# Experts' rows gathered and added by indirect DMA, a block's last product deferred, one low half in eight made by GpSimd

## The chip, the core and the metric

The kernel runs on one core of a Trainium2 chip. The engines are PE (TensorE, the matrix products), DVE (VectorE), ACT (ScalarE), GpSimd (POOL in the profile) and SP (SyncE, which here only issues DMAs). The metric is the device time of one execution in microseconds; lower is better.

## What is computed

A cross-attention of 8 x 64 latents over 8 x 1601 media rows, a self-attention within each group of 64, and a feed-forward with one shared and eight routed experts. The last part is what matters here; T is 512 tokens, D 512, the hidden width 2048:

```python
x = x + xattn(ctx_1024, layernorm(x), mask, ...)
x = x + attn(layernorm(x))
# feed-forward on x_flat = layernorm(x), 512 x 512
shared = silu(x_flat @ shared_w1.T) @ shared_w2.T
gate_logits = x_flat @ gate_w.T
top_k_gates, top_k_idx = top_k(gate_logits, 2)
top_k_gates = softmax(top_k_gates, axis=1)
gates = zeros((T, 8)).at[arange(T)[:, None], top_k_idx].set(top_k_gates)
h = einsum('td,ehd->teh', x_flat, experts_w1)
expert_out = einsum('teh,edh->ted', silu(h), experts_w2)
selected = einsum('ted,te->td', expert_out, gates)
x = x + (shared + selected)
```

## The kernel before

All products run in float16 with each operand split in two: a high half (the rounded value) and a low half (what is left), and three matmuls per product (L1367 to L1369, in `product`). The first part of the program (attention over the media rows, to about 721 us) isn't touched. The second, `second_half`, runs the self-attention, the shared expert (four quarters j of its hidden width, `hidden(j)` and `output(j)`, all 512 tokens at once) and then the routed experts.

Each of the nine weight sets comes in eight pieces of 1 MB (k = 0 for w1, 1 for w2, times four quarters j). SP loads a piece in float32 into a staging buffer `wst`, of which there are four, two for each k; ACT makes its high half (`high`, 128 x 2048, one instruction), DVE its low half (`low`, four instructions of 128 x 512), both into `weights_split`, which holds two sets. A load into a staging buffer waits until high and low of the piece that it replaces are done. The pieces of the expert after the next set in use are made during the first block of an expert (`next_weights`), in an order written out by hand between the steps of that block.

A routed expert works on blocks of 128 of its tokens. `all_blocks` reads from a table how many tokens expert e has, runs block 0, and, if there are more than 128, a loop over k = 1 to 3 with a block for each further 128. For this input there are eleven blocks: three experts have two, five have one. A block does, in this order:

- GpSimd (L1055 to L1062) makes `sel`, a one-hot selection matrix, one block ahead.
- PE gathers the block's rows with 32 matmuls against `sel` (L1487), transposes `sel` (L1491) and gathers the gates (L1494). Then it adds the block before to the output sum: `scatter`, eight matmuls of 512 columns (L1452) with the transposed selection into four PSUM banks, which hold the sum of all experts throughout.
- ACT and DVE copy the gathered rows (`xb` high and low); PE computes `b_hidden(j)` and, one quarter behind, `b_output(j)` into p_y; ACT applies silu and makes the hidden's high half, DVE its low half.
- At the end ACT and DVE split the block's y, times the gate, into `yb` high and low (`y_high`, `y_low`), for the next scatter.

The places of PE's order that matter are:

```python
            scatter(n, False)
            pe.wait_ge(s_xl, n + 1)
            b_hidden(0)
            for j in range(1, NJ):
                b_hidden(j)
                b_output(j - 1)
            b_output(NJ - 1)
```

After the last block there is a final scatter, DVE adds the residual to each bank (L1361) and SP stores the four parts (L1033).

## Time and profile before

| | us |
|---|---|
| median of three runs | 1159.07 (1154.56 to 1161.02) |
| the profiled execution | 1160.0 |
| its span in the profile | 1158.0 |
| first part, to the start of the second half | 721 |
| self-attention, routing and shared expert | 721 to 844 |
| eleven blocks of routed experts | 844.3 to 1150.3, 306.0 together |
| end: last y, scatter, residual, stores | 1150.3 to 1158.0 |

The profile gives for each engine the time in which it was busy, the idle time ahead of its instructions and what ended it, and the granted clock of PE (PEclk, 1.00 is full speed). A matmul of 512 columns occupies PE for 0.22 us at full clock; its row says 0.38, since matmuls overlap. "issue" is time in which an engine waited for nothing that the profile shows.

### The profile page before, as it was taken

How to read it: one execution, taken by the hardware profiler on the slowest of the kernel's cores; microseconds unless marked ns; L12 is line 12 of the kernel's file. 1: busy time of each engine (PE TensorE's matmuls, PEld its weight loads, DVE VectorE, ACT ScalarE, POOL GpSimd, SP SyncE). 2: the span in 40 equal slices, each digit the busy share in tenths (PEclk: the TensorE clock that was granted, in tenths of full speed). 3: DMA queues.
4: the chain of work that ended last, by engine and by line, in shares of the span. 5: the costliest groups of instructions: out<-in, count | busy, mean ns of one | idle time of the engine just before them, and what ended most of it. 6: DMA issues, size and time to landing. Idle time of an engine off the chain costs nothing. (4 is left out here: it accounts for less than half of the span.)

```text
span 1158.0 us, 23096 instructions
## 1 busy us (share of the span) xinstructions
PE 1071.5 (93%) x8948; PEld 735.5 (64%) x8948; DVE 795.3 (69%) x1631; ACT 543.7 (47%) x691; POOL 413.7 (36%) x749
## 2 busy tenths in 40 slices
PE   5569999999999999999999988799998899989997
PEld 3335685775866857758668566454466576766765
DVE  6733895977968959779599461667877647287272
ACT  3422543535635535356354331434676547277362
POOL 3731373672745736727557240000121111111100
PEclk9889999999999999999999998989999899998999
DMA  6361245345363454453634331423677645276141
GB/s 243 101 180 32 60 122 177 111 119 174 115 209 88 120 180 115 120 182 106 208 95 123 93 105 47 170 70 150 243 288 272 228 173 211 83 280 236 70 147 38
DMA packets 75595, 170.35 MB, mean 147 GB/s; under 512 B 20630, under 2 KB 41110, under 8 KB 66262
## 3 DMA queue, kind: packets, MB, share of 16 engines
q1 hardware_dynamic: 43248, 113.77, 28.2%
q0 software_dynamic: 18672, 28.62, 9.4%
q10 hardware_dynamic: 13558, 26.34, 6.7%
q8 instruction: 80, 1.31, 0.5%
q14 instruction: 37, 0.30, 0.1%
HBM read 110.98 MB, written 1.05 MB: 97 GB/s over the span
## 5 line engine op out<-in xcount | busy, mean ns | idle before, releaser
L716 PE MATMUL p_u<-probs_t,media_slots 128*128 128x256 f16 (+1 forms) x832 | 225.9, 272 | 10.6 <-DMA probs_t<-probs_turned 9.7
L718 PE MATMUL p_u<-probs_t,media_slots 128*128 128x256 f16 (+1 forms) x832 | 226.2, 272 | 0.0
L717 PE MATMUL p_u<-probs_t,media_slots 128*128 128x256 f16 (+1 forms) x832 | 225.8, 271 | 0.0
L1175 DVE SCALAR_TENSOR_TENSOR weights_split<-w_f,weights_split 128x512 f16<-128x512 f32 x288 | 178.4, 686 | 24.1 <-ACT weights_split L1072 23.6
L716 PE MATMUL p_sim<-media_cols,q_keyspace 128*128 128x384 f16 (+1 forms) x512 | 174.3, 340 | 8.9 <-DMA media_cols<-probs 8.9
L717 PE MATMUL p_sim<-media_cols,q_keyspace 128*128 128x384 f16 (+1 forms) x512 | 174.2, 340 | 0.0
L718 PE MATMUL p_sim<-media_cols,q_keyspace 128*128 128x384 f16 (+1 forms) x512 | 172.6, 337 | 0.0
L1072 ACT ACTIVATE weights_split<-w_f 128x2048 f16<-128x2048 f32 x72 | 135.0, 1899 | 20.7 <-DMA w_f<-w 11.7
L547 DVE CUSTOM_DVE_ANT_0 probs<-p_sim,mask_bias 128x384 f32<-128x384 f32 (+1 forms) x128 | 72.3, 585 | 99.9 <-PE p_sim L718 98.4
L207 POOL DMA_DIRECT2D media_cols<-probs x256 | 125.8, 499 | 38.5 <-DVE probs L533 33.8
L323 ACT ACTIVATE media_slots<-media_slots,residual 128x512 f16<-128x512 f32 x104 | 88.8, 873 | 97.3 <-DVE media_slots L496 97.0
L323 ACT ACTIVATE probs_pairs<-probs,residual 128x1728 f16<-128x1728 f32 x64 | 78.5, 1294 | 96.8 <-DVE residual L562 96.8
L220 POOL DMA_DIRECT2D probs_t<-residual x128 | 63.4, 503 | 165.1 <-DVE residual L575 142.5
L1367 PE MATMUL p_bank<-block_x_hi,weights_split 128*128 128x128 f16 x704 | 119.8, 219 | 0.0
L1368 PE MATMUL p_bank<-block_x_lo,weights_split 128*128 128x128 f16 x704 | 119.8, 219 | 0.0
L1369 PE MATMUL p_bank<-block_x_hi,weights_split 128*128 128x128 f16 x704 | 119.7, 219 | 0.0
L1055 POOL TENSOR_TENSOR pool_spare<-minus_half 128x1 f32<-128x1 f32 x11 | 5.9, 538 | 298.1 <-PE p_bank L1494 217.6
L716 PEld LDWEIGHTS p_u<-probs_t,media_slots 128*128 128x128 f16 (+1 forms) x832 | 80.7, 97 | 24.8 <-issue 12.1
L220 POOL DMA_DIRECT2D probs_t<-probs_turned x128 | 62.6, 497 | 89.4 <-DVE probs_turned L575 82.9
L718 PEld LDWEIGHTS p_u<-probs_t,media_slots 128*128 128x128 f16 (+1 forms) x832 | 80.5, 97 | 12.1
L717 PEld LDWEIGHTS p_u<-probs_t,media_slots 128*128 128x128 f16 (+1 forms) x832 | 80.4, 97 | 11.9
L496 DVE SCALAR_TENSOR_TENSOR media_slots<-media_slots,residual 128x512 f16<-128x512 f32 x104 | 80.7, 775 | 0.7 <-ACT media_slots L323 0.3
(255 smaller groups left out, 2258.7 us busy)
## 6 DMA issues: line engine op xcount, KB each, us to landing
w_f<-w SPq DMA_DIRECT2D x72, 1024.0 KB, 5.2
media_slots<-ctx ACTq DMA_DIRECT2D x12, 1536.0 KB, 7.1
media_cols<-probs SPq DMA_DIRECT2D x192, 48.0 KB, 2.2
media_cols<-probs POOLq DMA_DIRECT2D x192, 48.0 KB, 1.9
probs_t<-residual SPq DMA_DIRECT2D x128, 56.0 KB, 2.4
probs_t<-residual POOLq DMA_DIRECT2D x128, 56.0 KB, 2.1
probs_t<-probs_turned SPq DMA_DIRECT2D x128, 56.0 KB, 2.4
probs_t<-probs_turned POOLq DMA_DIRECT2D x128, 56.0 KB, 2.1
```

The lines of the kernel that those rows point to most:

```text
L207: queue.dma_start(xT[Q * c:Q * c + Q, a, k:k + n, :, :].rearrange("p k t j -> p k (t j)"), turned(g)[Q * a:Q * a + Q, c, :, :, :].rearrang ...
L220: queue.dma_start(pT[t // 2][Q * c:Q * c + Q, t % 2, a, :, :], pturn[t % 2][Q * a:Q * a + Q, c, :, :]).then_inc(ready[t], ONE_DMA)
L323: return act.activation(out_, in_, ACT.Copy, scale=scale)
L496: return dve.scalar_tensor_tensor(out_, in_, scale, hi, ALU.mult, ALU.subtract)
L716: pe.matmul(out_, lhs[0], rhs[0], start=first, stop=False)
L717: pe.matmul(out_, lhs[0], rhs[1], start=False, stop=False)
L718: return pe.matmul(out_, lhs[1], rhs[0], start=False, stop=last)
L1072: return act.activation(out_, in_, ACT.Copy, scale=scale)
L1175: last = dve.scalar_tensor_tensor(lo[:, t, :], wst[k][j % 2][:, t, :], WEIGHT_SCALE, hi[:, t, :], ALU.mult, ALU.subtract)
L1367: pe.matmul(out_, lhs[0], rhs[0], start=first, stop=False)
L1368: pe.matmul(out_, lhs[0], rhs[1], start=False, stop=False)
L1369: return pe.matmul(out_, lhs[1], rhs[0], start=False, stop=last)
```

## The change

The gather and the scatter leave PE. At routing time, DVE computes for each token and expert its place in the expert's list, and PE, with one-hot matrices (made by DVE for expert 0 and by GpSimd for the others) and 32 small matmuls (L1556 of the new program), turns that into a table: for each block, 128 token numbers and their gates. The places of a list that no chosen token takes are filled with tokens that did not choose the expert, with gate 0. The split rows of the normalised x are stored to a DRAM tensor `ffn_rows` (512 x 1024 float16). For a block, GpSimd issues an indirect DMA that gathers 128 rows of `ffn_rows` into `xg`, PE transposes them in eight matmuls, and ACT and DVE copy them to `xb`. The result y is one float32 tile `yb`, made by ACT alone; GpSimd adds it to the rows of the output in DRAM with an indirect DMA that accumulates. The output first gets the residual plus the shared expert, 1 MB, stored by GpSimd in block 0. Each add waits until the one before has landed.

The last b_output of a block runs behind the transposes of the next one (`last_output`). The staging buffers are six in place of four from set 2 on, the two more being the space of `heads_t` and `wout_split`. And the low half of piece (j=0, k=1) of sets 2 to 8 is made by GpSimd in two instructions of 128 x 2048, in the block in which DVE made it before.

The diff, cut to its core:

```diff
+    ffn_rows = nc.dram_tensor("ffn_rows", (TOK, 2 * D), F16, kind="Internal").ap()
...
+    wst = [sb(f"w_f32_{i}", [P, 4, HC], F32)[:] for i in range(4)]
+    wst += [b[:].rearrange("p h t d -> p (h t d)").bitcast(F32).rearrange("p (t c) -> p t c", t=4) for b in (headsT, woutb)]
+    onehot = woutb[:].rearrange("p h t d -> p (h t d)").rearrange("p (e t s) -> p e t s", e=E, t=TT)
...
+    def staging(s, j, k):
...
+        q = 2 * NJ * (s - 2) + 2 * j + k
+        r = q % len(wst)
+        return r, (4 if r < 4 else 0) + q // len(wst) + 1
+    def replaced(s, j, k):
...
+        q = 2 * NJ * (s - 2) + 2 * j + k
+        if q < len(wst):
+            return (1, 2 + q % 2, q // 2) if q < 4 else None
+        q -= len(wst)
+        return 2 + q // (2 * NJ), q % (2 * NJ) // 2, q % 2
+    def by_pool(s, j, k):
+        return s >= 2 and (j, k) == (0, 1)
+    def low_ready(eng, s, j, k):
+        if by_pool(s, j, k):
+            eng.wait_ge(s_wlp, 2 * (s - 1))
+        elif k == 0 or s < 2:
+            eng.wait_ge(s_wlo[k], NJ * s + j + 1)
+        else:
+            eng.wait_ge(s_wlo[k], NJ * 2 + (NJ - 1) * (s - 2) + j)
...
-        with sp.Fori(1, NSETS) as s:
+        for s in range(NSETS):
             for j in range(NJ):
-                load(s, j, False)
...
+                for k, w in enumerate((w1, w2)):
+                    if s > 0 or j >= 2:
+                        before_it = replaced(s, j, k)
+                        if before_it is not None:
+                            ps, pj, pk = before_it
+                            sp.wait_ge(s_wh[pk], NJ * ps + pj + 1)
+                            low_ready(sp, ps, pj, pk)
+                        elif staging(s, j, k)[0] == 4:
+                            sp.wait_ge(s_xr, 32)
+                        else:
+                            sp.wait_ge(s_tm, 2)
+                    sp.dma_start(wst[staging(s, j, k)[0]], w[s, j]).then_inc(s_wl[staging(s, j, k)[0]], 16)
...
+        for h, ready in enumerate((s_r3h, s_r3l)):
+            pool.wait_ge(ready, TT)
+            pool.dma_start(ffn_rows[:, h * D:(h + 1) * D].rearrange("(t p) d -> p t d", p=P), x3r[h]).then_inc(s_xr, 16)
+        def onehots(experts):
+            for e in experts:
+                for i in range(TT):
+                    last = pool.tensor_scalar(onehot[:, e, i, :], iota[:, 0:P], row_of[:, i, e:e + 1], None, ALU.is_equal)
+            last.then_inc(s_oh, 1)
+        def rows_to_gather(col, n):
+            pool.tensor_copy(gather_at[:], token_at[:, col]).then_inc(s_at, 1)
+            pool.wait_ge(s_at, n + 1)
+            pool.tensor_tensor(spare[:, 0:1], half[:, 0:1], half[:, 0:1], ALU.add)
+            pool.indirect_dma_start(xg[:], None, ffn_rows, bass.IndirectOffsetOnAxis(ap=gather_at[:, 0:1], axis=0)).then_inc(s_ga, 16)
+        def slots_of(col):
+            pool.tensor_copy(slot_gate[:], gate_at[:, col])
+            pool.tensor_copy(add_at[:], token_at[:, col]).then_inc(s_gs, 1)
+        def add_rows(n):
+            pool.wait_ge(s_yr, n)
+            pool.wait_ge(s_gs, n)
+            pool.wait_ge(s_add, n * 16)
+            pool.tensor_tensor(spare[:, 1:2], half[:, 0:1], half[:, 0:1], ALU.add)
+            pool.indirect_dma_start(out_rows, bass.IndirectOffsetOnAxis(ap=add_at[:, 0:1], axis=0), yb[:], None, compute_op=ALU.add).then_inc(s_add, 16)
+        def low(s, j, k, parity, chunk):
+            hi, lo = split_weights(parity, chunk, k)
+            pool.wait_ge(s_wh[k], NJ * s + j + 1)
+            w = wst[staging(s, j, k)[0]]
+            pool.tensor_scalar(w, w, WEIGHT_SCALE, None, ALU.mult).then_inc(s_wlp, 1)
+            pool.wait_ge(s_wlp, 2 * (s - 2) + 1)
+            pool.tensor_tensor(lo, w, hi, ALU.subtract).then_inc(s_wlp, 1)
...
+        pool.wait_ge(s_pos, ROW_OF)
+        onehots(range(1, 4))
+        pool.wait_ge(s_tab, 1)
+        pool.wait_ge(s_xr, 32)
+        rows_to_gather(slice(0, 1), 0)
+        onehots(range(4, E))
         def block_(e, k, n, parity, prefetch):
...
-            pool.tensor_tensor(slot_now[:], slot[:, :, experts].rearrange("p t o -> p (t o)"),
-                               block_start[:, ks].broadcast_to((P, TT)), ALU.subtract).then_inc(s_sn, 1)
-            pool.wait_ge(s_sn, n + 1)
-            pool.tensor_tensor(spare[:], half[:, 0:1], half[:, 0:1], ALU.add)
-            pool.tensor_copy(gnow[:], gsplit[:, :, experts, :].rearrange("p t o h -> p t (o h)"))
-            for i in range(TT):
-                last = pool.tensor_scalar(sel[:, i, :], iota[:, 0:P], slot_now[:, i:i + 1], None, ALU.is_equal)
-            last.then_inc(s_sel, 1)
-        pool.wait_ge(s_iota, 2)
-        all_blocks(pool, block_)
+            col = slice(e * KB + k, e * KB + k + 1) if isinstance(k, int) else bass.ds(k + e * KB, 1)
+            if e == 0 and isinstance(k, int):
+                pool.wait_ge(s_ye, TT)
+                pool.dma_start(out_rows.rearrange("(t p) d -> p t d", p=P), x2[:]).then_inc(s_add, 16)
+            else:
+                if e == 1:
+                    pool.wait_ge(s_tab, 2)
+                pool.wait_ge(s_tr, n)
+                pool.tensor_tensor(spare[:, 2:3], half[:, 0:1], half[:, 0:1], ALU.add)
+                rows_to_gather(col, n)
+                add_rows(n)
+                pool.wait_ge(s_add, n * 16 + 16)
+                pool.tensor_tensor(spare[:, 3:4], half[:, 0:1], half[:, 0:1], ALU.add)
+            slots_of(col)
+            if prefetch:
+                low(e + 2, 0, 1, 1 - parity, 0)
+        total = all_blocks(pool, block_)
+        add_rows(total)
+        pool.wait_ge(s_add, total * 16 + 16)
...
-        def y_high(n):
-            act.wait_ge(s_by, n + 1)
-            act.wait_ge(s_gs, n + 1)
-            copy(yb[0][:], p_y[:], gslot[:, 0:1]).then_inc(s_yh, 1)
+        def block_y(n):
+            act.wait_ge(s_by, n)
+            act.wait_ge(s_gs, n)
+            act.wait_ge(s_add, n * 16)
+            copy(yb[:], p_y[:], slot_gate[:, 0:1]).then_inc(s_yr, 1)
...
-            y_high(n)
-            act.wait_ge(s_gp, n * 2 + 1)
-            copy(xb[0][:], pb[4][:].rearrange("p (t q) -> p t q", q=P)).then_inc(s_xh, 1)
+            act.wait_ge(s_tr, n + 1)
+            copy(xb[0][:], p_x[0].rearrange("p (t q) -> p t q", q=P)).then_inc(s_xh, 1)
             next_weights(0)
-            act.wait_ge(s_gs, n + 2)
-            act.wait_ge(s_sc, n + 1)
-            copy(selT[:], p_selT).then_inc(s_stc, 1)
+            if not (e == 0 and isinstance(k, int)):
+                block_y(n)
...
-            y_low(n)
-            dve.wait_ge(s_xh, n + 1)
-            dve.wait_ge(s_gp, n * 2 + 2)
-            dve.tensor_copy(xb[1][:], pb[5][:].rearrange("p (t q) -> p t q", q=P)).then_inc(s_xl, 1)
-            dve.wait_ge(s_tr, n + 2)
-            dve.wait_ge(s_yl, n + 1)
-            dve.tensor_copy(gslot[:], p_gate).then_inc(s_gs, 1)
+            dve.wait_ge(s_tr, n + 1)
+            dve.tensor_copy(xb[1][:], p_x[1].rearrange("p (t q) -> p t q", q=P)).then_inc(s_xl, 1)
+            if e == 0 and isinstance(k, int):
+                for i in range(TT):
+                    dve.wait_ge(s_yp, (NJ - 1) * TT + i + 1)
+                    dve.scalar_tensor_tensor(x2[:, i, :], pb[i][:], UNSCALE, x2[:, i, :], ALU.mult, ALU.add).then_inc(s_ye, 1)
+                slot_table(1, slice(KB, E * KB))
             next_weights(0)
...
+        def slot_table(experts):
+            for e in experts:
+                for i in range(TT):
+                    last = pe.matmul(p_t[:, TABLE + e * KB * 3:TABLE + (e + 1) * KB * 3], onehot[:, e, i, :],
+                                     entries[:, i, e, :, :].rearrange("p k c -> p (k c)"), start=i == 0, stop=i == TT - 1)
+            last.then_inc(s_tm, 1)
+        def rows_transposed(n):
+            pe.wait_ge(s_ga, n * 16 + 16)
+            for h in range(2):
+                for dt in range(DT):
+                    last = pe.transpose(p_x[h][:, dt * P:(dt + 1) * P], xg[:, h * D + dt * P:h * D + (dt + 1) * P], ident16[:])
+            last.then_inc(s_tr, 1)
...
+        slot_table(range(0, 1))
         output(2)
...
+        pe.wait_ge(s_hf, HT * NJ)
+        rows_transposed(0)
         output(NJ - 1)
-        def scatter(n, final):
-            pe.wait_ge(s_yl, n + 1)
-            for i in range(TT):
-                for h in range(2):
-                    last = pe.matmul(pb[i][:], selT[:, i * P:(i + 1) * P], yb[h][:], start=False, stop=final and h == 1)
-                if final:
-                    last.then_inc(s_yp, 1)
-            if not final:
-                last.then_inc(s_sc, 1)
+        pe.wait_ge(s_oh, 2)
+        pe.wait_ge(s_tab, 1)
+        slot_table(range(1, E))
+        def last_output(e, parity, n):
+            low_ready(pe, e + 1, NJ - 1, 1)
+            pe.wait_ge(s_bl, n * NJ)
+            w = split_weights(parity, NJ - 1, 1)
+            for ht in range(HT):
+                last = product(p_y[:], [v[:, NJ - 1, ht * P:(ht + 1) * P] for v in bT], [v[:, ht, :] for v in w], False, ht == HT - 1)
+            last.then_inc(s_by, 1)
...
+                if j == 0 and not first:
+                    pe.wait_ge(s_yr, n)
                 pe.wait_ge(s_bl, n * NJ + (j + 1))
                 w = split_weights(parity, j, 1)
                 for ht in range(HT):
-                    last = product(p_y[:], [v[:, j, ht * P:(ht + 1) * P] for v in bT], [v[:, ht, :] for v in w],
-                                   j == 0 and ht == 0, j == NJ - 1 and ht == HT - 1)
-                if j == NJ - 1:
-                    last.then_inc(s_by, 1)
-            pe.wait_ge(s_sel, n + 1)
-            for h in range(2):
-                for dt in range(DT):
-                    for i in range(TT):
-                        last = pe.matmul(pb[4 + h][:, dt * P:(dt + 1) * P], x3r[h][:, i, dt * P:(dt + 1) * P], sel[:, i, :],
-                                         start=i == 0, stop=i == TT - 1)
-                last.then_inc(s_gp, 1)
-            for i in range(TT):
-                pe.transpose(p_selT[:, i * P:(i + 1) * P], sel[:, i, :], ident16[:])
-            for i in range(TT):
-                for h in range(2):
-                    last = pe.matmul(p_gate, sel[:, i, :], gnow[:, i, h:h + 1], start=i == 0 and h == 0, stop=i == TT - 1 and h == 1)
-            last.then_inc(s_tr, 1)
-            scatter(n, False)
+                    product(p_y[:], [v[:, j, ht * P:(ht + 1) * P] for v in bT], [v[:, ht, :] for v in w], j == 0 and ht == 0, False)
+            first = e == 0 and isinstance(k, int)
+            if not first:
+                pe.wait_ge(s_bf, n * NJ)
+                rows_transposed(n)
+                if isinstance(k, int):
+                    last_output(e - 1, 1 - parity, n)
+                else:
+                    last_output(e, parity, n)
...
-            b_output(NJ - 1)
         total = all_blocks(pe, block_)
-        scatter(total, True)
+        last_output(E - 1, 1 - (E - 1) % 2, total)
```

On PE before, from one expert's last product of a block (`weights_split,block_hidden_*`, L1367 to L1369) over the branch to the next block; `selection` is `sel`, `selection_t` its transpose, `heads_t` the rows of x:

```order
L1369 MATMUL p_bank<-weights_split,block_hidden_lo 128x512
L1003 COMPARE_AND_BRANCH
L1004 UNCONDITIONAL_BRANCH
L1004 ISA
L1005 COMPARE_AND_BRANCH
L1483 ISA
L1487 MATMUL p_bank<-selection,heads_t_hi 128x128 [waits selection_ready]
L1487 MATMUL p_bank<-selection,heads_t_hi 128x128 x15
L1487 MATMUL p_bank<-selection,heads_t_lo 128x128 x16
L1491 MATMUL p_bank<-ident_f,selection 128x128 x4
L1494 MATMUL p_bank<-gates_now,selection 128x1 x8
L1452 MATMUL p_bank<-block_y_hi,selection_t 128x512 [waits block_y_lo_ready]
```

On PE after, the same place (`block_rows` is `xg`, the gathered rows; L1479 to L1481 are `product`):

```order
L1045 COMPARE_AND_BRANCH
L1046 UNCONDITIONAL_BRANCH
L1046 ISA
L1047 COMPARE_AND_BRANCH
L1611 ISA
L1561 ISA [waits block_hidden_ready]
L1564 MATMUL p_bank<-ident_f,block_rows 128x128 [waits block_rows_gathered]
L1564 MATMUL p_bank<-ident_f,block_rows 128x128 x7
L1479 MATMUL p_bank<-weights_split,block_hidden_hi 128x512 [waits block_hidden_lo_ready,w2_lo_ready]
L1480 MATMUL p_bank<-weights_split,block_hidden_hi 128x512
L1481 MATMUL p_bank<-weights_split,block_hidden_lo 128x512
...
L1479 MATMUL p_bank<-block_x_hi,weights_split 128x128 [waits block_x_lo_ready,block_x_hi_ready]
```

The gather, the gate products and the scatter are gone from PE; eight transposes have come, and the last product of the block before, twelve matmuls, now stands behind them, ahead of the first use of `block_x_lo`.

On GpSimd before, one block:

```order
L1055 TENSOR_TENSOR pool_spare<-minus_half 128x1 [waits selection_transposed]
L1056 TENSOR_TENSOR slot_now<-slot,block_start 128x4
L1059 TENSOR_TENSOR pool_spare<-minus_half 128x1 [waits slot_now_ready]
L1060 COPY gates_now<-gates_split 128x8
L1062 TENSOR_SCALAR selection<-iota,slot_now 128x128 x4
```

On GpSimd after, the first block of expert 2 (counted from 0), from its gather on:

```order
L1102 TENSOR_TENSOR pool_spare<-minus_half 128x1 [waits gather_rows_ready]
L1103 DMA block_rows<-ffn_rows,gather_rows 128x1024
L1112 REGISTER_ALU [waits slot_gate_ready,block_y_ready]
L1113 TENSOR_TENSOR pool_spare<-minus_half 128x1 [waits rows_added]
L1114 DMA out<-block_y,add_rows 512x512
L1144 REGISTER_ALU
L1145 TENSOR_TENSOR pool_spare<-minus_half 128x1 [waits rows_added]
L1106 COPY slot_gate<-gate_at_slot 128x1
L1107 COPY add_rows<-token_at_slot 128x1
L1120 TENSOR_SCALAR wout_split<-wout_split 128x2048 [waits w2_hi_ready]
L1122 TENSOR_TENSOR weights_split<-wout_split,weights_split 128x2048 [waits w2_first_scaled_then_lo]
L1045 COMPARE_AND_BRANCH
```

GpSimd now has two DMAs and three waits in a block ahead of the two 2048-column instructions, and the next gather stands behind these.

On SP after, the loads around the eighth piece of set 3 (`w2_first_scaled_then_lo` is GpSimd's semaphore):

```order
L1072 DMA w_f_2<-w 128x2048 [waits w1_lo_ready,w1_hi_ready]
L1072 DMA w_f_3<-w 128x2048 [waits w2_first_scaled_then_lo,w2_hi_ready]
L1072 DMA heads_t<-w 128x2048 [waits w1_lo_ready,w1_hi_ready]
L1072 DMA wout_split<-w 128x2048 [waits w2_lo_ready,w2_hi_ready]
L1072 DMA w_f_0<-w 128x2048 [waits w1_lo_ready,w1_hi_ready]
L1072 DMA w_f_1<-w 128x2048 [waits w2_lo_ready,w2_hi_ready]
```

The second of these rows, the load of the eighth piece of set 3, takes the buffer of that set's second piece and so waits for GpSimd's low half; the loads of set 4 stand behind it.

## Rows read from the trace of the kernel before

**Rows 1.** Page, part 1: busy us, share of the span, instructions.

```profile
PE 1071.5 (93%) x8948; PEld 735.5 (64%) x8948; DVE 795.3 (69%) x1631; ACT 543.7 (47%) x691; POOL 413.7 (36%) x749
```

**Rows 2.** Windows, the eleven blocks: us, busy by engine (instructions), PEclk, DMA share, GB/s.

```profile
844.26:873.29 29.03, 25.36 (x294) 18.31 (x292) 23.69 (x39) 21.19 (x19) 4.56 (x8) 1.00 0.75 267
873.29:904.33 31.04, 26.93 (x292) 19.27 (x293) 23.48 (x39) 21.08 (x19) 4.92 (x8) 0.95 0.76 280
904.33:934.02 29.69, 27.91 (x294) 19.78 (x295) 21.03 (x36) 20.39 (x18) 4.68 (x8) 0.89 0.69 247
934.02:959.60 25.58, 25.24 (x293) 18.28 (x292) 5.82 (x10) 6.91 (x12) 2.99 (x8) 1.00 0.23 84
959.60:985.20 25.60, 25.21 (x293) 18.43 (x294) 21.80 (x36) 20.96 (x19) 4.56 (x8) 1.00 0.68 247
985.20:1011.11 25.91, 25.32 (x293) 18.36 (x292) 6.08 (x11) 6.98 (x12) 2.99 (x8) 1.00 0.22 83
1011.11:1040.27 29.16, 25.36 (x292) 18.32 (x293) 24.43 (x40) 21.58 (x20) 4.56 (x8) 1.00 0.72 251
1040.27:1069.90 29.63, 27.87 (x293) 19.70 (x294) 20.93 (x36) 20.39 (x18) 4.68 (x8) 0.88 0.69 252
1069.90:1095.56 25.66, 25.33 (x294) 18.39 (x292) 5.91 (x11) 6.90 (x12) 2.99 (x8) 1.00 0.23 84
1095.56:1123.46 27.90, 25.36 (x292) 18.26 (x293) 23.94 (x40) 21.66 (x20) 4.56 (x8) 1.00 0.45 153
1123.46:1150.28 26.82, 26.81 (x292) 19.93 (x292) 4.03 (x7) 6.10 (x10) 0.00 (x0) 0.94 0.01 2
```

**Rows 3.** Chain of waits, three places: start us, us, what.

```profile
...
900.54 3.79 issue
...
959.60 1.96 PE p_bank L1487 x32
961.56 0.22 PE p_bank L1491 x4
961.97 1.75 PE p_bank L1452 x8
...
1150.31 0.70 ACT block_y_hi L1072
```

**Rows 4.** Timeline, DVE, ACT and GpSimd: start us, us, engine, instruction [idle before].

```profile
814.01 7.31 DVE L1175 SCALAR_TENSOR_TENSOR weights_split<-w_f,weights_split 128x512 f16<-128x512 f32 x12 [7.81 <-ACT weights_split L1072]
...
840.57 0.74 DVE L1327 SCALAR_TENSOR_TENSOR block_y_lo<-p_bank,slot_gate,block_y_hi 128x512 f16<-128x512 f32 x1
...
845.36 0.60 ACT L1072 ACTIVATE block_x_hi<-p_bank 128x512 f16<-128x512 f32 x1 [6.70 <-PE p_bank L1487]
845.85 1.90 ACT L1072 ACTIVATE weights_split<-w_f 128x2048 f16<-128x2048 f32 x1
...
847.42 3.92 POOL L1062 TENSOR_SCALAR selection<-iota,slot_now 128x128 f16<-128x128 f32 x4
...
876.82 2.50 DVE L1175 SCALAR_TENSOR_TENSOR weights_split<-w_f,weights_split 128x512 f16<-128x512 f32 x4 [0.25 <-ACT weights_split L1072]
```

**Rows 5.** Line L1062 of GpSimd: duration in ns min/median/max, start times.

```profile
L1062 POOL TENSOR_SCALAR selection<-iota,slot_now x44: 596/605/1572, 839.5 to 1102.0; 128x128 f16<-128x128 f32 x44
```

**Rows 6.** Groups by form, GpSimd: count, busy us, mean ns, idle before.

```profile
L288 POOL TENSOR_SCALAR q_now_lo<-heads_t_lo,head_of_row 128x256 f16<-128x256 f16 x14 | 12.7, 912 | 0.0
...
L277 POOL MEMSET mask_u<- 128x1664 uint8 x1 | 1.5, 1475 | 0.0
...
L261 POOL DMA_DIRECT2D probs_t<-gamma_media x1 | 0.8, 812 | 0.8 <-POOLq L1516 0.8
```

**Rows 7.** DMA issues: tile, queue, count, KB each, median us to landing.

```profile
w_f<-w SPq DMA_DIRECT2D x72, 1024.0 KB, 5.2
...
out<-residual SPq DMA_DIRECT2D x4, 256.0 KB, 2.2
probs_t<-gamma_media POOLq DMA_DIRECT2D x1, 256.0 KB, 6.8
```

More of the change, by code:

```diff
@@ L70, in perceiver_kernel @@
         xres = keep("residual", [P, TT, D], F32)
[L71 to L72 removed]
+        headsT = keep("heads_t", [P, 2, NT, TOK], F16)
+        woutb = keep("wout_split", [P, 2, DT, D], F16)
+        oT, wo = ([b[:, h] for h in range(2)] for b in (headsT, woutb))
         gw = [keep("gate_w_hi", [P, DT, E], F16), keep("gate_w_lo", [P, DT, E], F16)]
@@ L873, in second_half @@
     E = gw[0].shape[2]
-    assert NJ == 4 and NSETS == E + 1 and E % 2 == 0 and TOK % P == 0
+    KB = TOK // P
+    assert NJ == 4 and NSETS == E + 1 and E % 2 == 0 and TOK % P == 0 and KB == TT
+    oT, wo = ([b[:, h] for h in range(2)] for b in (headsT, woutb))
+    out_rows = out.rearrange("b n d -> (b n) d")
+    ffn_rows = nc.dram_tensor("ffn_rows", (TOK, 2 * D), F16, kind="Internal").ap()
     def sb(name, shape, dt):
@@ L972, in second_half @@
     s_cnt = sem("counts_ready")
-    s_wl = [[sem(f"w{k + 1}_loaded{i}") for i in range(2)] for k in range(2)]
+    s_wl = [sem(f"w_loaded{i}") for i in range(len(wst))]
+    s_wlp = sem("w2_first_scaled_then_lo")
     s_wh = [sem(f"w{k + 1}_hi_ready") for k in range(2)]
@@ new lines, in _ @@
+        dve.wait_ge(s_pos, 1)
+        dve.tensor_tensor(place_step[1], place_step[0], earlier, ALU.subtract).then_inc(s_pos, 1)
+        dve.wait_ge(s_pos, 2)
+        dve.tensor_tensor(place_step[2], earlier, place_step[1], ALU.subtract).then_inc(s_pos, 1)
+        dve.wait_ge(s_pos, 3)
+        dve.tensor_tensor(place_step[3], place_step[2], chosen[:], ALU.mult).then_inc(s_pos, 1)
+        dve.wait_ge(s_pos, 4)
+        dve.tensor_tensor(place_of[:], place_step[1], place_step[3], ALU.add).then_inc(s_pos, 1)
@@ new lines, in _ @@
+        dve.wait_ge(s_pos, 5)
+        for k in range(2):
+            dve.tensor_scalar(at_least[:, k, :, :], place_of[:], (k + 1) * P - 0.5, None, ALU.is_gt)
+        dve.tensor_scalar(in_block[:, :, :, 3], place_of[:], 3 * P - 0.5, None, ALU.is_gt).then_inc(s_pos, 1)
+        dve.wait_ge(s_pos, 6)
+        dve.scalar_tensor_tensor(place_step[0], at_least[:, 0, :, :], -float(P), place_of[:], ALU.mult, ALU.add)
+        dve.tensor_scalar(in_block[:, :, :, 0], at_least[:, 0, :, :], -1.0, 1.0, ALU.mult, ALU.add)
@@ new lines, in _ @@
+        per_block = in_block.rearrange("p t e k -> p (t e) k")
+        for c, what in enumerate((token[:].rearrange("p t (e o) -> p (t e) o", o=1), gsplit[:, :, :, 0:1].rearrange("p t e o -> p (t e) o"),
+                                  gsplit[:, :, :, 1:2].rearrange("p t e o -> p (t e) o"))):
+            dve.tensor_tensor(entries[:, :, :, :, c].rearrange("p t e k -> p (t e) k"), per_block, what.broadcast_to((P, TT * E, KB)), ALU.mult)
+        dve.wait_ge(s_pos, ROW_OF)
+        for i in range(TT):
+            last = dve.tensor_scalar(onehot[:, 0, i, :], iota[:, 0:P], row_of[:, i, 0:1], None, ALU.is_equal)
@@ L1301, in _ @@
+        last.then_inc(s_pos, 1)
         dve.wait_ge(s_rt, 4)
-        dve.tensor_scalar(slot[:], rank1[:], -1.0, None, ALU.add).then_inc(s_rt, 1)
-        counts = p_t[0:1, TT * E:(TT + 1) * E]
-        dve.tensor_copy(table[0:1, 0:E], counts)
-        dve.tensor_scalar(run[:, 3, PAD:], counts, P + 0.5, 1.0, ALU.is_gt, ALU.add).then_inc(s_rt, 1)
+        dve.tensor_copy(table[0:1, 0:E], counts[:])
+        dve.tensor_scalar(run[:, 3, PAD:], counts[:], P + 0.5, 1.0, ALU.is_gt, ALU.add).then_inc(s_rt, 1)
```

147 lines of the change are left out of this document (74 added, 73 removed).

## Prediction

> **What bounds the kernel now.** I read the busy totals first: PE is busy for 93% of the span, and no other engine comes near [rows 1]. The change lies behind 844 us, so I then cut that end into its eleven blocks, at each block's first gather product [rows 2]. See there that PE's busy time hardly differs between blocks (25.2 to 27.9 us) and that a block lasts 25.6 to 31.0. Seven of them make the next expert's weights (all but the fourth, sixth, ninth and eleventh): DVE is busy for 21 to 24 us in these and for 4 to 6 in the others, yet the fifth, which makes weights, lasts 25.60 like the fourth, which doesn't. So PE sets the time of a block, and DVE, ACT and the weight loads stand just behind it. What is over 25.6 comes in two forms: up to 3.8 us of "issue" ahead of four of the first gather products [rows 3], and a granted clock of 0.88 to 0.95 in the blocks after such a pause, that is PE at the lower of its two levels, 1.2 GHz, for a part of them [rows 2]. Both belong to the end of an expert that has one block, where all engines jump over the code of its further blocks. The change keeps this jump, so I keep these losses in full. The chain of waits of a block without them shows what the change removes [rows 3].
>
> **The products that go.** Gather 1.96 us, four transposes and eight gate products, then scatter 1.75: from 959.60 to 963.72, 4.12 us in each block [rows 3]. In their place stand eight transposes of rows that a DMA has gathered: four take 0.22 [rows 3], so 0.44. That leaves 3.7 us in each of 11 blocks, 40.7 in all. Taken from the lengths in [rows 2] (306.0 together), the blocks become 265.3, and the seven that make weights 176.2 of that, 21.9 to 27.3 each. The deferral itself, the last product behind the next block's transposes, adds no product. b_output(2) already covers the last hidden low: PE is busy for 25.24 of the fourth block's 25.58 us [rows 2]. So I count nothing for it; the other way it costs nothing either, as the product stands ahead of work that does not need it.
>
> **DVE and ACT.** DVE loses in such a block one weight piece, 2.5 us as four instructions of 0.6, and block_y_lo and the gate copy, 0.74 and, with one column, some 0.1 [rows 4]: 23.7 becomes 20.3. ACT trades selection_t for nothing and keeps its y: 21.2 becomes 20.6. Both stay under 21.9. Without one piece less, DVE would need 22.8, and be the bound of the fifth block by 0.9.
>
> **GpSimd becomes a chain.** Before, it needed 4.6 us in a block. Now, in order: gather n, wait for y, add n, wait until that has landed, two small copies, then the low half of piece 1, and only behind this the gather for the next block (the order of GpSimd after the change, in the section on it). SP's queue is in it too: the load of piece 7 replaces piece 1 in its buffer and waits for GpSimd's low, and all later loads are queued behind. ACT makes piece 7's high ahead of the next block's xb. I follow it from T, PE's first transpose of a block: transposes 0.44; last product, twelve of 0.22 (the scatter's eight take 1.75), 2.6; y on ACT 0.7; a small instruction of GpSimd 0.2; the issue of the add 0.8 (as that of a 256 KB load); its landing between 2.2 (256 KB stored at the end) and 6.8 (256 KB issued by GpSimd at the start), I take the middle 4.5, since no accumulating or indirect transfer is in this trace and weight loads run beside it; copies and semaphores 0.6. That is 9.8 [rows 3, 6, 7]. Then two instructions of 2048 elements. GpSimd's TENSOR_SCALAR takes 0.60 us for 128 elements and 0.91 for 256, 2.5 ns per element, so 5.4 each, 10.8; beside a burst of DVE four of the short ones took 3.92, 0.98 each, 0.4 more, so 11.6 [rows 4 to 6]. Then the load 5.2, ACT's high 1.9, xb high 0.6 and xb low 0.7 (as block_y_lo, the same shape) [rows 4, 7]: 29.8 behind T. The next block needs xb 3.05 behind its own T. So a weight-making block can't be shorter than **26.7 us**. The other path, low and then gather n+1 (9.8 + 11.6 + 0.2 + 0.8 + 4.5 = 26.9 to the next T), gives about the same. Against the seven lengths less 3.7, 26.7 adds 1.4, 0, 0.7, 4.8, 1.2, 0.8 and 2.5: 11.4 us is given back.
>
> Its bounds: the cheapest row of GpSimd, a memset of 1664 columns in 1.48 us, is 0.9 ns per element, 3.6 us for both instructions [rows 6]; with the short landing the chain is under 17 us and adds nothing. At the dearest, each element goes like the slowest short instruction, 1.57 in place of 0.60, which makes the two 28 us and the floor over 40 [rows 5]. I take the middle price, since rows show it for the same operation at two sizes [rows 5, 6].
>
> The Trainium skill (GPSIMD Engine Reference, § 3.1) measured a two-input tensor_tensor of 2048 fp32 columns on GpSimd at 4.5 us. By it the floor would be an estimated 0.9 lower; no run here has shown it yet.
>
> **The rest.** The weight loads: DMA's share is 0.75 of the first block [rows 2], 21.8 us at full use; some 0.75 MB more of gathered and added rows at the 356 GB/s that 267 at 0.75 makes is 2.1, 23.9 in all, under 26.7. Two more staging buffers cost nothing and let the loads run ahead while an expert's second block makes no weights. Routing: some 22 small DVE instructions of 0.15 to 0.25 more, about 5.5 us, fall into a stretch where DVE then waited for 7.8 [rows 4]: nothing. GpSimd's last 16 one-hots start at about 828, 9.7 us if undisturbed, 15.7 at the mean beside DVE; PE wants them at 845. Nothing then, up to 8 late if all take 1.57. PE gets 32 products with 12 columns, 0.055 each, 1.8, and loses two worth 0.25: **+1.5**. End: from PE's last product of the last block to the end of the span were 7.7 us. Now y 0.7, small instruction 0.2, issue 0.8, landing 4.5, end 0.6: 6.8, say **-1.0** (between -3.2 and +1.4) [rows 3, 6, 7]. The first half is untouched.
>
> **Sum.** -40.7 + 11.4 + 1.5 - 1.0 = -28.8. From the profiled execution's 1160.0 that is 1131.2; this lies 0.9 above the median of the three runs, 1159.1, so I give **1130.3**.
>
> **Rivals.** First, *PE stays the bound*: GpSimd is quick and the add lands early, nothing is given back, -40.2: 1119. For it speaks that GpSimd's memset is much cheaper than its tensor_scalar [rows 6].
>
> Second, *GpSimd's chain is dear, and the kernel slower*. The place is the low of piece 1 in the seven blocks. The gain is gone where the floor is 176.2 + 40.2 over seven, 30.9, which is where the two instructions take 15.8 us in place of 11.6, or the add and they together 4.2 more. If both stretch as the four instructions did (0.98 over 0.605, 1.62), they take 17.5, the floor is 32.6, 52.0 us is given back, and the time is 1159.1 + 11.8: 1171. For it: DVE runs two-input instructions nearly without break. Against: the short instructions wait for a turn once each, and a long one may wait no oftener.
>
> Third, *DVE is held while GpSimd reads*. In [rows 4, 5] GpSimd's instructions wait beside DVE's and hardly slow them, but these read only 128 elements. If a long one holds DVE for its whole 5.4, DVE has 20.3 + 10.8 = 31.1 us in each of the seven, 41.5 given back: 1160, no change. The Trainium skill (SBUF — State Buffer, § Who interferes with whom) states this as its rule: a GpSimd instruction that reads SBUF and a DVE one with two SBUF inputs exclude each other, the first to start keeping the shared port to its end. The delays of up to 1.0 us on GpSimd's side in these rows agree; that DVE is held as long, no row shows.
>
> That the change doesn't do what it says I exclude: PE's order has the products gone.
>
> **How the numbers follow.** Forecast 0.46, PE the bound 0.22, DVE held 0.15 (a third of it faster, half unchanged, the rest slower), GpSimd dear 0.17. The range leaves out the dear case and reaches from the quick one with the cheapest end (1116) to DVE held (1162). 0.5% (5.8 us) is about what a measurement can tell. Faster 0.73, same 0.08, slower 0.19.
>
> **What would show it.** PE's busy sum per block falls by 3.7 to some 21.5. Weight-making blocks last about 26.7, the others 22. GpSimd's two long instructions take 5 to 6 us each; the add lands in 4 to 5. DVE's instructions for the weights keep 0.68; if they grow to several us, the third case holds. The load of the eighth piece starts as GpSimd's low ends. It is wrong if GpSimd's long instructions take over 8 us each, if PE waits for a gather for over 4 us in these blocks, or if the "issue" pauses spread to further blocks.

## The result, and the profile after

The changed kernel took **1207.36 us** (1205.13 to 1214.39), the kernel before 1160.05 (1154.56 to 1161.9) in the same rounds: ratio 1.043, interval 1.037 to 1.048. It is slower by 47 us where 29 less were forecast. PE (TensorE), DVE (VectorE), ACT (ScalarE), POOL (GpSimd) and SP (SyncE) stand for the engines below, as in the profile. The profiled execution spans 1204.5 us. The page, part 1:

```profile
PE 1044.9 (87%) x8486; PEld 709.7 (59%) x8486; DVE 822.3 (68%) x1604; ACT 537.0 (45%) x679; POOL 533.4 (44%) x803
```

Against [rows 1], PE has 462 instructions fewer, but only 27 us less work. DVE lost 27 instructions and is busy for 27 us more. Now the windows by block, from PE's first transpose of a block to that of the next (columns as in [rows 2]); the second block of the eleven to the fifth, and the last:

```profile
875.25:909.42 34.17, 25.64 (x248) 16.95 (x249) 29.30 (x37) 20.59 (x18) 16.57 (x11) 0.85 0.57 205
909.42:949.69 40.27, 23.38 (x248) 16.45 (x249) 26.35 (x33) 20.59 (x18) 19.68 (x11) 0.80 0.54 207
949.69:973.68 23.99, 23.75 (x248) 16.57 (x249) 4.27 (x7) 6.19 (x10) 4.27 (x9) 0.91 0.58 222
973.68:1011.97 38.29, 21.70 (x248) 15.77 (x248) 26.18 (x32) 20.59 (x18) 21.21 (x11) 0.82 0.31 108
...
1166.53:1195.40 28.87, 27.30 (x260) 17.89 (x260) 4.27 (x7) 6.19 (x10) 2.79 (x5) 0.90 0.08 11
```

Three of the four blocks that make no weights take 24, near the forecast 22; the last takes 28.87, since its own last product falls into its window as well (260 instructions of PE in place of 248). The six weight-making blocks with such a window take 33 to 40, where 26.7 was forecast, and no engine is busy for more than 30 of it: a chain. PE's granted clock, near 1.00 in most of [rows 2], is 0.80 to 0.91 in these windows, so even its own products take longer after the waits (0.43 us each and not 0.22 at the start of the block below). The chain of waits through the third block:

```profile
909.42 0.97 PE p_bank L1564 x8
...
914.42 0.69 ACT block_y L1158
...
916.32 8.86 DMA out<-block_y,add_rows
925.25 5.84 POOL pool_spare L1145
931.35 5.34 POOL wout_split L1120
937.32 3.87 issue
941.19 0.64 POOL pool_spare L1141
942.37 7.27 DMA block_rows<-ffn_rows,gather_rows
949.69 1.03 PE p_bank L1564 x8
```

From y (`block_y`) on it runs through GpSimd and its two transfers, and through nothing else. The prediction had named a sign of being wrong: PE waiting for a gather for over 4 us. It came; PE's waits for gathers, behind 845 us (us in total, times, longest):

```profile
PE p_bank L1564 <- DMA block_rows<-ffn_rows,gather_rows: 57.8, 5, 16.9
```

GpSimd's timeline of the same block, then DVE's:

```profile
915.27 0.19 POOL L1113 TENSOR_TENSOR pool_spare<-minus_half 128x1 f32<-128x1 f32 x1 [12.55 <-ACT block_y L1158]
916.32 1.63 POOL L1114 DMA_INDIRECT out<-block_y,add_rows  x1 [0.86 <-issue]
925.25 5.84 POOL L1145 TENSOR_TENSOR pool_spare<-minus_half 128x1 f32<-128x1 f32 x1 [7.30 <-DMA out<-block_y,add_rows]
...
931.32 5.37 POOL L1120 TENSOR_SCALAR wout_split<-wout_split 128x2048 f32<-128x2048 f32 x1
936.77 4.46 POOL L1122 TENSOR_TENSOR weights_split<-wout_split,weights_split 128x2048 f16<-128x2048 f32 x1
```

```profile
923.13 4.90 DVE L1260 SCALAR_TENSOR_TENSOR weights_split<-w_f,weights_split 128x512 f16<-128x512 f32 x8
927.95 0.69 DVE L1455 TENSOR_TENSOR block_hidden_lo<-block_hidden_f,block_hidden_hi 128x512 f16<-128x512 f32 x1
928.55 2.49 DVE L1260 SCALAR_TENSOR_TENSOR weights_split<-w_f,weights_split 128x512 f16<-128x512 f32 x4
931.53 3.98 DVE L1455 TENSOR_TENSOR block_hidden_lo<-block_hidden_f,block_hidden_hi 128x512 f16<-128x512 f32 x1 [0.49 <-ACT block_hidden_hi L1158]
935.43 6.34 DVE L1260 SCALAR_TENSOR_TENSOR weights_split<-heads_t,weights_split 128x512 f16<-128x512 f32 x4
948.31 1.90 DVE L1260 SCALAR_TENSOR_TENSOR weights_split<-wout_split,weights_split 128x512 f16<-128x512 f32 x3 [6.54 <-ACT weights_split L1158]
```

Read the two side by side. DVE works without a pause from 923.13 to 931.04, and GpSimd's small instruction of one column, which takes 0.19 when alone, starts at 925.25 and ends at 931.09, in DVE's first pause. Then GpSimd's long instructions run, and it is DVE's turn: one of its instructions takes 3.98 where 0.69 is usual, and a group of four 6.34 where 2.50 is [rows 4]. Last, SP's queue, whose loads stand in order:

```profile
915.43 0.33 SPq L1072 DMA_DIRECT2D heads_t<-w  x1
941.30 0.33 SPq L1072 DMA_DIRECT2D wout_split<-w  x1
941.72 2.24 SPq L1072 DMA_DIRECT2D w_f<-w  x4
```

For 26 us it issues nothing, since the eighth piece's load waits for GpSimd's low half of the second; when that ends (941.23) it and five more leave within some 3 us. The first, the eighth piece, lands in 5.0 us, as a load in [rows 7]; the four into `w_f` behind it take 10.7 (median) and the last 16.8. DVE waits for the eighth piece's high half (6.54, in the last row above).

### The profile page after: what moved, and what is told of

Read it like the earlier page. It is cut to its first block and busy times, and to the rows that moved or that the text cites. A ratio compares the mean times of both kernels' runs of the same rounds, so it can differ in the third digit from the quotient of the medians.

```text
span 1204.5 us, 22055 instructions
## 1 busy us (share of the span) xinstructions
PE 1044.9 (87%) x8486; PEld 709.7 (59%) x8486; DVE 822.3 (68%) x1604; ACT 537.0 (45%) x679; POOL 533.4 (44%) x803
## 5 line engine op out<-in xcount | busy, mean ns | idle before, releaser
L717 PE MATMUL p_u<-probs_t,media_slots 128*128 128x256 f16 (+1 forms) x832 | 226.5, 272 | 11.8 <-DMA probs_t<-probs_turned 11.3
L1260 DVE SCALAR_TENSOR_TENSOR weights_split<-w_f,weights_split 128x512 f16<-128x512 f32 x196 | 137.5, 766 | 22.5 <-ACT weights_split L1158 22.4
L1158 ACT ACTIVATE weights_split<-w_f 128x2048 f16<-128x2048 f32 x54 | 101.6, 1900 | 61.1 <-DMA w_f<-w 52.1
L1479 PE MATMUL p_bank<-block_x_hi,weights_split 128*128 128x128 f16 x704 | 121.2, 220 | 1.2 <-issue 1.2
L1481 PE MATMUL p_bank<-block_x_hi,weights_split 128*128 128x128 f16 x704 | 121.2, 220 | 0.0
L1455 DVE TENSOR_TENSOR block_hidden_lo<-block_hidden_f,block_hidden_hi 128x512 f16<-128x512 f32 x44 | 51.6, 1174 | 93.3 <-ACT block_hidden_hi L1158 93.3
L1479 PE MATMUL p_bank<-weights_split,block_hidden_hi 128*128 128x512 f16 x176 | 74.8, 425 | 21.8 <-DVE block_hidden_lo L1455 20.6
```

Of the source, the lines that this page charges most:

```text
L717: pe.matmul(out_, lhs[0], rhs[0], start=first, stop=False)
L1158: return act.activation(out_, in_, ACT.Copy, scale=scale)
L1260: last = dve.scalar_tensor_tensor(lo[:, t, :], wst[staging(s, j, k)[0]][:, t, :], WEIGHT_SCALE, hi[:, t, :], ALU.mult, ALU.subtract)
L1479: pe.matmul(out_, lhs[0], rhs[0], start=first, stop=False)
L1481: return pe.matmul(out_, lhs[1], rhs[0], start=False, stop=last)
```

## The experiments

Two theories stood against each other: **A**, the time is lost in the length of GpSimd's series of steps (its transfers, waits and the low half, one behind the other), and **B**, in VectorE's being held up while GpSimd's instructions read SBUF. All medians beside the kernel before, which took 1157.3 to 1158.6 in these rounds.

**The low half back on VectorE.** In GpSimd's block, and after the first piece in VectorE's:

```diff
-            if prefetch:
-                low(e + 2, 0, 1, 1 - parity, 0)
...
             next_weights(0)
+            next_weights(1)
             hidden_low(0)
```

> The changed kernel with its second idea alone undone: VectorE makes all eight low halves, GpSimd only gathers and adds. Theory A (the loss is the length of GpSimd's series of steps: gather, its landing, wait for y, add, its landing, the two long instructions, next gather): the weight-making blocks come down from 34 to 40 us to about 24.5, that of the blocks without weights, whose chain is the same but for the low half; 1207 - 7 x 12 = about 1123. Theory B (the loss is VectorE held while GpSimd reads, so that its results come late): nothing is held any more, also about 1120 to 1130. Both theories: VectorE's groups of four weight instructions at 2.5 us throughout. If neither holds (the gathers and adds by themselves are dear), it stays over 1160.

Measured: **1134.14** (1132.46 to 1140.10), ratio 0.981 (0.977 to 0.986), 11 us over what A expected. Both theories expected a time near this, so the run does not tell them apart. VectorE's groups are back at 2.5, the blocks from the second on at 24 to 28. So the gathers, adds and deferral are worth 24 us, and GpSimd's low half costs 73: it alone turned the sign.

**The gather one block ahead**, alone and with the low half on VectorE. GpSimd issues it as soon as PE has turned the rows that lie in the tile (cut; the line with "next block's col" stands for a choice by the token count between this expert's next block and the next expert's first):

```diff
-                pool.wait_ge(s_tr, n)
-                pool.tensor_tensor(spare[:, 2:3], half[:, 0:1], half[:, 0:1], ALU.add)
-                rows_to_gather(col, n)
+                pool.wait_ge(s_tr, n + 1)
+                pool.tensor_tensor(spare[:, 2:3], half[:, 0:1], half[:, 0:1], ALU.add)
+                rows_to_gather(next block's col, n + 1)
                 add_rows(n)
```

> The changed kernel, low half still on GpSimd, but each block's rows are gathered one block ahead: GpSimd issues the gather as soon as TensorE has turned the rows of the block before, ahead of the add and of the two long instructions, so the gather lies on no chain. Theory A (length of GpSimd's series): the gather's issue and landing (about 8.5 us) and the low half (10 us) leave TensorE's path, all blocks come down to 22 to 24 us: 1207 - 7 x 13 = about 1105 to 1120. Theory B (VectorE held): VectorE needs 20.3 us per weight-making block plus 2 x 4 us held = 28.5 us, so these blocks only fall from 36 to 28.5: about 1150.

> Both: low half back on VectorE, gather one block ahead. GpSimd is off every path. TensorE needs 21.7 to 22 us per block and VectorE 23.7 per weight-making block: 7 x 23.7 + 4 x 22 = 254 us for the eleven blocks instead of 349: about 1110; theory A and B agree on it. If the transfers under the weight loads cost elsewhere (landing of weight pieces later), it stays near the time of the kernel with the low half on VectorE alone.

Measured: **1196.87** (ratio 1.035, 1.028 to 1.042) and **1126.92** (1124.21 to 1129.22; 0.974, 0.969 to 0.978). The first is a miss for both theories. Its chain shows why: with the gather away, the eighth piece's load sets the block (the chain of waits of this kernel, same place):

```profile
916.56 10.32 DMA out<-block_y,add_rows
926.95 4.71 POOL pool_spare L1157
931.90 5.35 POOL wout_split L1121
937.34 4.46 POOL weights_split L1123
941.86 4.92 DMA wout_split<-w
946.80 1.92 ACT weights_split L1170
949.35 1.89 DVE weights_split L1272 x3
951.25 0.34 DVE block_x_lo L1470
```

Two chains leave GpSimd's low half and are nearly as long, the gather's and the load's. Taking away the first is worth only 10 us, since the second, which also passes through the landing of the add and the low half, stays. The second kernel is the fastest of this study, but 17 us over the 1110 that both theories expected. Its third block, which makes weights, and its fourth, in windows:

```profile
899.00:923.10 24.10, 21.83 (x251) 16.00 (x252) 21.30 (x37) 19.94 (x18) 7.41 (x9) 1.00 0.95 348
923.10:946.90 23.80, 21.86 (x252) 15.71 (x250) 7.39 (x13) 6.71 (x11) 5.50 (x9) 1.00 0.45 151
```

**GpSimd as long at work, without reads.** The low half on VectorE, and in its place 36 memsets (`WRITES`) of a tile that nothing reads:

```diff
+                for i in range(WRITES):
+                    pool.wait_ge(s_scratch, WRITES * e + i)
+                    pool.memset(scratch[:], 0.0).then_inc(s_scratch, 1)
```

> The low half back on VectorE, and in its place on GpSimd 36 memsets of a small scratch tile that read nothing and take about 10 us: GpSimd's series stays as long as in the changed kernel, VectorE is not held by its reads. (They write a scratch tile that nothing reads; the output is the same.) Theory A: the weight-making blocks stay at 33 to 37 us, 1190 to 1207. Theory B: they fall to the 28 us that VectorE and this chain need at most, 1150 or less.

Measured: **1187.68** (ratio 1.027, 1.023 to 1.032); the memsets took 10.33 us per block, its weight-making blocks 31 to 36. That is theory A's value, within 3 us. With nobody held, and with no load waiting for GpSimd, 10 us more in its series cost 54 us over 1134.

**The low half ahead of the add's landing.** So the theory became A2: what counts is where the low half stands.

```diff
                 add_rows(n)
+                if prefetch:
+                    low(e + 2, 0, 1, 1 - parity, 0)
                 pool.wait_ge(s_add, n * 16 + 16)
...
             slots_of(col)
-            if prefetch:
+            if prefetch and e == 0:
                 low(e + 2, 0, 1, 1 - parity, 0)
```

> The changed kernel, all its work kept, but GpSimd makes its low half right after it has issued the add, and waits for the add's landing only behind it: the landing (7 to 10 us) and the small instruction behind it (up to 7.3 us) lie under the low half instead of ahead of it. Theory A2 (the loss is where the low half stands: its end, late by landing and held small instruction, frees the staging buffer that the eighth piece's load waits for, with SyncE's other loads queued behind, and releases the next gather): the low half runs from about 7.5 to 18 us of the block, then load 4.9, ScalarE 1.9, VectorE 2.5, rows 0.4: weight-making blocks of about 28.5 us instead of 34 to 40, total 1207 - 6 x 8.3 = about 1155. Theory B (VectorE held by the reads is what costs): it reads as much as before, so the blocks keep most of their length, over 1185.

> The same, and the rows gathered one block ahead as well. Theory A2: the chain over the gather is gone, the one over the eighth piece's load stays and is as long (28): blocks of 28 us, within 10 us of the kernel with the low half first alone, about 1145 to 1155. If the gather's landing was the longer of the two, it gains 10 to 20 more, 1135. Theory B: over 1180.

Measured: **1161.44** (1155.24 to 1164.82; ratio 1.003, 1.001 to 1.005) and **1159.36** (1.002, 0.999 to 1.004). The same instructions in another order are worth 46 us, as A2 has it. The first is 6 us above its 1155, the second 4 above the top of its 1145 to 1155. GpSimd's timeline of the first, same block:

```profile
915.04 1.63 POOL L1114 DMA_INDIRECT out<-block_y,add_rows  x1 [0.85 <-issue]
916.13 5.99 POOL L1120 TENSOR_SCALAR wout_split<-wout_split 128x2048 f32<-128x2048 f32 x1
922.21 4.47 POOL L1122 TENSOR_TENSOR weights_split<-wout_split,weights_split 128x2048 f16<-128x2048 f32 x1
926.64 0.64 POOL L1147 TENSOR_TENSOR pool_spare<-minus_half 128x1 f32<-128x1 f32 x1
```

The add has landed by 926.64, and the low half ends 19.3 us behind the block's first transpose (907.40), where it was 31.8. What is left over the version with the low half on VectorE is 27 us, and the traces say where: PE now waits for VectorE. Its waits for `block_hidden_lo`, behind 845 us, with the low half first and with it on VectorE:

```profile
PE p_bank L1481 <- DVE block_hidden_lo L1457: 21.8, 10, 3.2
```

```profile
PE p_bank L1476 <- DVE block_hidden_lo L1451: 2.6, 6, 0.4
```

That is 19 us; PE's busy time is 8 longer as well (1038.3 and 1030.4), at a lower granted clock (0.964 and 0.968 over the whole run).

**The price of VectorE held.** To the fastest version, in which nobody waits for GpSimd, work is added behind the copies of a weight-making block: 28 or 14 additions of 160 columns, or the 36 memsets.

```diff
+                    pool.tensor_tensor(scratch[:], x2[:, 0, 0:160], x2[:, 1, 0:160], ALU.add).then_inc(s_scratch, 1)
```

> The price of VectorE held, by itself: the version with the low half on VectorE and the gather one block ahead (1127), in which nobody waits for GpSimd, and in each weight-making block GpSimd adds two fp32 pieces of 160 columns into a scratch tile 28 times, about 10 us (nothing reads the result). Theory B: VectorE is held as by the long instructions, 8 us per such block, and VectorE, then at 31, sets the block: 1127 + 7 x 7 = about 1175. Theory A2: VectorE's instructions get in between the short ones, at most 2 us per block, 1127 to 1140.

> Its twin: the same place, 36 memsets of the same scratch tile, some 10 us, with no reads. Both theories: GpSimd's writes hold nobody and nobody waits for GpSimd, within 5 us of 1127.

> A mend of the run with reads off the path, where 28 additions took 17.7 us and not 10, so that the next gather came late too. 14 of them here: about 9 us of GpSimd in each weight-making block, as long as the memsets of the twin (1128.5), and the gather is in time. What is left over the twin is the price of VectorE held by itself. Of the 30 us that the longer run cost, VectorE's instructions at 3.5 to 3.8 us for four instead of 2.5 during the reads: 9 us of reads lengthen them by 3.5 us per block and VectorE has some slack (20 to 24 of 24 us): if VectorE's holding costs by itself, 7 x 2.5 = 17 us, 1146; if only the late gather cost, within 3 us of 1128.5.

Measured: 28 additions **1156.84** (0.999 to 1.003 of before), memsets **1128.53** (0.971 to 0.976), 14 additions **1154.23** (0.993 to 0.998). The memsets cost nothing (1.6 us). The longer run is inconclusive by itself: its additions took 18 to 27 us per block, where some 10 were meant, and the next gather came late. In the shorter one they took 11.8 (the memsets 10.3) and the gather came in time; 27 us over 1126.92 remain, 26 over the run with memsets. Its groups on DVE and on GpSimd, behind 845 us:

```profile
L1275 DVE SCALAR_TENSOR_TENSOR weights_split<-w_f,weights_split 128x512 f16<-128x512 f32 x152 | 111.4, 797 | 10.2 <-ACT weights_split L1173 9.9
L1470 DVE TENSOR_TENSOR block_hidden_lo<-block_hidden_f,block_hidden_hi 128x512 f16<-128x512 f32 x44 | 34.1, 775 | 69.5 <-ACT block_hidden_hi L1173 69.5
```

```profile
L1163 POOL TENSOR_TENSOR scratch<-residual 128x160 f32<-128x160 f32 x98 | 82.5, 842 | 7.1
```

In the version without the additions these DVE instructions take 687 and 690 ns. With the two groups for the other buffers (36 each, 0.80 in place of 0.69), DVE is busy for 29 us more, and the kernel is 27 longer; expected were 17. The two totals agree, but that each held microsecond reached the end is not shown: PE waits 10 us longer for DVE's two products (17.8 in place of 7.7), and its own busy time is 12 longer at a lower granted clock (1040.2 and 1028.1). The holding thus shows in two places, PE's waits and its clock.

**The deferral undone**, in the fastest version:

```diff
-                pe.wait_ge(s_bf, n * NJ)
-                rows_transposed(n)
                 if isinstance(k, int):
                     last_output(e - 1, 1 - parity, n)
                 else:
                     last_output(e, parity, n)
+                rows_transposed(n)
```

> The fastest version so far (low half on VectorE, gather one block ahead, 1127) with the block's last product put back ahead of the next block's transposes: the other part of the change undone. Theory D1 (deferral covers something): TensorE then stands idle while ScalarE and VectorE make the last hidden piece (0.6 + 0.63 + 0.69 us and their start) and again while they copy the new rows (0.6 and 0.4), about 3 us more per block: 1127 + 10 x 3 = 1157. Theory D2 (worth nothing, as the prediction counted it): within 5 us of 1127.

Measured: **1139.85** (1139.47 to 1142.36), so the deferral is worth 12.9 us, between the two expectations. PE's waits, behind 845 us, without it and with it (us in total, times, longest):

```profile
PE p_bank L1488 <- DVE block_hidden_lo L1463: 10.8, 6, 1.8
...
PE p_bank L1488 <- ACT block_x_hi L1166: 4.8, 7, 0.7
```

```profile
PE p_bank L1488 <- DVE block_hidden_lo L1463: 2.6, 6, 0.4
```

The wait for the copy of the new rows (`block_x_hi`) is gone and the one for the hidden's low half is shorter, 13.0 us together.

**A scatter that only writes**, on the changed kernel: `compute_op=ALU.add` left out of the indirect DMA, so that the rows are written over and the experts' sums are missing.

> The changed kernel, with the scatter writing the rows instead of adding them to what is there; the part left out is the addition, so the sums of the experts are missing from the output. It prices the landing of the add, 7 to 10 us where 4.5 was forecast. If the read of the old rows makes it long, the landing falls to 3 to 5 us, and with it the blocks: 1207 - 7 x 4 = about 1180. If it is the time of any indirect transfer among the weight loads, it stays at 6 to 8 us and the kernel at 1200 to 1207.

Measured: **1187.82** (ratio 1.026, 1.022 to 1.031). From issue to landing the median falls from 7.5 to 5.1 us, the issue itself from 1.62 to 1.03. So 2.4 us of the add are the price of adding; if all of it reaches the end in seven blocks, that is 17 of the 20 us gained. The rest of the transfer stays in the chain.

## Why the prediction was wrong

- **Products removed: right.** PE is busy for 21.8 us in a block at full clock (fastest version), where 21.5 were forecast. The low half on VectorE with the gather ahead gives 1126.92, in reach of the first rival's 1119.
- **The deferral, counted at nothing: too little.** The runs priced it at 12.9 us. I had read the cover from a block whose PE was busy throughout, and left out the wait for the new rows' copies. Since the deferral is in the changed kernel, this is an error in what the parts are worth, not in the sum.
- **GpSimd's long instructions, 11.6: right in kind, dear by 1.7.** They took 5.37 and 4.46 in the third block, 9.9 with the gap. The two-input one agrees with the 4.5 that the Trainium skill (GPSIMD Engine Reference, § 3.1) states.
- **The landing and issue of the transfers: the step that failed first.** The term was 0.2 + 0.8 + 4.5, the middle of two plain 256 KB transfers. From y's end (915.11) to the landing (925.25) the add took 10.1, and from the low's end (941.23) the gather 8.5: 7.6 more together. The dear end of my bounds, 0.8 + 6.8, was only the median of what came for the add, 7.5 with its issue, over all eleven blocks. The scatter that only writes puts 2.4 of this on the adding.
- **GpSimd's small instruction, 0.2 and no wait: the second.** It stood still for 5.8 us behind DVE's burst, in three of the seven blocks 5.8 to 7.3. The rows that I went by showed waits of at most 1 us, and I took the largest for a bound. But the trace of before held the warning: the same small instruction took 3.99 us once, beside 24 instructions of DVE in one burst:

```profile
834.16 3.99 POOL L1055 TENSOR_TENSOR pool_spare<-minus_half 128x1 f32<-128x1 f32 x1 [80.55 <-PE p_bank L1444]
825.97 14.68 DVE L1175 SCALAR_TENSOR_TENSOR weights_split<-w_f,weights_split 128x512 f16<-128x512 f32 x24 [0.40 <-ACT weights_split L1072]
```

- **The sum for this block:** forecast from transpose to transpose 26.9, measured 40.27. Add 4.6, gather 3.0, small instruction 5.8, y 2.0 later at PE's lower clock, the copies 0.4 and the long instructions 1.7 cheaper: 13.3 more.
- **The second rival had the place and the sign right.** Its break-even stood where the add and the low half take 4.2 us more; this block took 13.3 more, and its 1171 was passed by 36 us. It blamed the long instructions, which were cheap, and not what stands ahead of them. It was left out of the range, which so missed the time.
- **The third rival came true beside it, not in its place.** In the changed kernel the instructions of L1260 and L1455 are 50 us longer in all than at 0.69 each, 3.6 per long GpSimd instruction, where the rival had 5.4. What of it reaches the end once the low half stands first is the 27 us between the low half first (1161) and on VectorE (1134). The Trainium skill (SBUF — State Buffer, § Who interferes with whom) says that a GpSimd instruction that reads SBUF and a DVE one with two SBUF inputs shut each other out and one that only writes does not: the pair 1154 and 1128.5 agrees, and so does the small instruction that stood behind DVE, the rule's other direction, which I had quoted and not applied.
- **What the 77 us between 1130 and 1207 are**, by the runs: the low half's place behind the add's landing 46, its reads (less the work it takes off DVE) 27, 73 together over the version with the low half on VectorE, 1134. The split depends on what is undone first: with memsets in the low half's place, the length alone costs 54 over 1134, and the reads and the load's wait 20 on top. Of the forecast, 11.4 were charged to the low half's chain; without it stood 1119, so the rest was 15 us too good. 7 of these are the gather's place (1134 to 1127). Some 2 are the end, forecast at 6.8 us behind PE's last product and measured at 9.1 (1195.40 to 1204.5), so that it costs 1.4 and gives nothing back; the last 6 I can't lay on a term.

## What to carry to other kernels

Before work is given to an idle engine, write down what stands ahead of it in that engine's queue (here a wait for a transfer's landing) and who waits behind it (a gather, a buffer, all later loads); the same instructions cost 46 us less one wait earlier. A wait for a landing belongs behind all work that does not need it. When you bound a wait from rows of before, look for the neighbour's longest burst and not for the usual one. And an engine's idle time is not free if its reads shut out a neighbour: price both directions, since the small instruction of the idle engine can also stand behind the busy one's burst.

## What the runs showed of the hardware that I had not expected

- A one-column GpSimd instruction took 0.19 us alone and 5.81, 5.84 and 7.34 behind unbroken DVE instructions with two inputs in SBUF (changed kernel); it ended in DVE's first pause each time.
- An indirect DMA of 128 rows of 2 KB took 6.3 us from issue to landing as a gather, the first 1.2 of it the issue; as an add 7.5 and 1.62, as a plain scatter 5.1 and 1.03 (medians of the whole, means of the issue, beside weight loads).
- GpSimd's additions of 160 columns, which DVE's instructions get in between, took 0.84 us each beside it and held it about 0.3 us each; GpSimd's memsets (0.23 each) held nobody: DVE's instructions took 0.69 beside them.
